# Modulation weights in one f32 pass over three buffers and queues, and one tile's bf16 copy made on VectorE

## The chip, the cores and the metric

The kernel runs on all 8 cores of one Trainium2 chip. Each core has the engines TensorE (PE, with its weight loads as PEld), VectorE (DVE), ScalarE (ACT), GpSimd (POOL) and SyncE (SP); SP, ACT and POOL issue DMA transfers. Each core computes two of the 16 batch entries, and no core waits for another. The metric is the device time of the slowest core, in microseconds.

## The reference

One layer of an "adaptive layer norm" block over 16 x 2048 tokens of 1024 features. A small matrix product makes six modulation vectors per batch entry, which scale, shift and gate two sublayers.

```python
def _layernorm(x, axis=-1, eps=1e-5): ...
L0_attn_x: (16, 2048, 1024) f32;  L0_c: (16, 1024);  L0_wmod: (1024, 6144)

mod = (_silu(L0_c) @ L0_wmod).reshape(16, 6, 1, -1)
sa, ca, ga, sb, cb, gb = (mod[:, i] for i in range(6))
ga = (2 * (ga >= 0) - 1) * jnp.maximum(jnp.abs(ga), 0.25)
gb = (2 * (gb >= 0) - 1) * jnp.maximum(jnp.abs(gb), 0.25)
h = _layernorm(x, axis=-1) * (1 + ca) + sa
x = x + ga * _L0_attn_ref(h, W_el, b_el, W_le, b_le)
h = _layernorm(x, axis=-1) * (1 + cb) + sb
x = x + gb * _L0_ffn_ref(h, W1, W2, ln_g, ln_b, router_W, router_b, raw_U, raw_V, gamma)

# _L0_attn_ref: a filter over the 1024 features whose coefficients hang on one number D,
#   counted from the first row of h; then 24 sign bits, a code correction, and its projection:
x1 = jnp.fft.ifft(jnp.fft.fft(x, axis=-1) * filt, axis=-1).real
bits = (x1 @ W_el + b_el > 0);  return x1 + golay_correct(bits) @ W_le + b_le

# _L0_ffn_ref: gelu(x @ W1.T) @ W2.T (hidden 4096) plus a router over 512 slots, 8 of them kept:
r = clip(layernorm(x) @ router_W.T + router_b);  phi, idx = top_k(softplus(r), 8)
dyn = einsum(h_lat * Z, unit_rows(raw_V)[idx]) * gamma;  return static + dyn
```

## The kernel before

`build_nc` writes the whole program of a core, one instruction after the other; the order of its calls is the order on each engine's queue. A class `Ctx` puts the waits in. Every operation names keys that it reads and writes. `op` and `dma` (L122 is the issue of a transfer) look up who last wrote or read these keys and make the engine wait for that one's semaphore. Two habits of it matter here. For an operation of another engine, `_ensure_inc` (from L51) waits for the first increment that it finds at or behind that operation in its engine's program, and puts one on the operation itself only where there is none. For a transfer, `_dep` (from L70) waits until all transfers issued so far on that transfer's stream have landed.

The program has two parts. The first one runs once: it makes the modulation vectors, then the filter matrix, then loads and prepares the weights. Almost every step of it needs the one before.

*The modulation stage* (L348 to L390). `wmod` is 1024 x 6144 in f32. Three pieces of 2048 columns are taken one after the other; for each, eight chunks of 128 rows (`dc`) are loaded by POOL into one of two halves of the tile `w2tw`, cast to bf16 by the transfer, and 16 matmuls with 128 x 128 weights and 4 moving columns (`silc`, the bf16 silu of the conditioning) sum them in one bank of `pbig`. After a piece DVE copies 16 columns of sums to `modt` (L363). A second pass then loads the 2 x 1024 columns of the gates `ga` and `gb` again, as f32 by SP, in 32 transfers of 128 x 512 into two halves of `stg32`, multiplies them in f32 by `silc32`, and overwrites those columns of `modt` (L388). Transposes of `modt` (L304, copies at L398), one-row arithmetic on DVE and ACT and the matmuls with the cosine and sine tables (f32 too, 256 of them with one moving column) follow.

*The tile loop.* A core has 16 tiles of 256 tokens. `phaseA(ti)` is a generator that normalises a tile, filters it and routes it; `phaseB(ti)` runs the two large products of a tile (W1 in `w1t`, kept in SBUF; W2 in quarters loaded by SP from a bf16 copy in HBM, `w2bf_scr`, into `w2tw`) and pulls the next tile's `phaseA` along in pieces. `emit_xin(ti)` loads a tile twice: SP loads the f32 copy `xt` in 8 transfers, POOL the bf16 copy `xtb` in 8 more, cast by the transfer. All 8 of `xtb` write one key, so each waits for the one before; those of `xt` are on one stream, with the same effect. `xtb` is what `phaseA` starts from: sums by PE (`onecb`) and squares by ACT (L841).

The order at the start of the loop, at the end of `build_nc`:

```python
    emit_xin(0)
    emit_weight_tail()     # POOL: 8 loads of w1t, 32 conversions of W2 to w2bf_scr
    ...                    # the rest of phaseA(0)
    emit_xin(1)
    for ti in range(n_tiles):
        gen = phaseA(ti + 1) if ti + 1 < n_tiles else None
        phaseB(ti, gen)    # first: w2_load(0), w2_load(1), then three pieces of phaseA(ti + 1)
```

Most matmuls are recorded at L300, the body of the helper `t_mm`, so the tiles tell them apart. In the profile `silc` stands for `silc32` as well.

Of the kernel before, what the change touches and what calls it, by code (L numbers as in the profile page):

```python
# [6 lines left out]
F32 = mybir.dt.float32  # L7
# [164 lines left out]
def build_nc(ntpb=SEQ // T):  # L172
    import ml_dtypes
    nc = bass.Bass("TRN2", target_bir_lowering=False)  # L174
    cx = Ctx(nc)
# [5 lines left out]
    wmodh = nc.dram_tensor("wmod", [E, 6 * E], F32, kind="ExternalInput").ap()  # L181
# [29 lines left out]
    w2tw = A("w2tw", [128, 2, 4, E], BF16)  # L211
# [6 lines left out]
    modt = A("modt", [128, 48, 4], F32)  # L218
# [10 lines left out]
    xt = A("xt", [128, 8, T], F32)  # L229
    xtb = A("xtb", [128, 8, T], BF16)  # L230
# [5 lines left out]
    stg32 = A("stg32", [128, 2, NB], F32)  # L236
# [26 lines left out]
    silc = A("silc", [128, 8, 4], BF16)  # L263
    silc32 = A("silc32", [128, 8, 4], F32)
# [17 lines left out]
    pbig = nc.alloc_psum_tensor("pbig", [128, 8, T], F32)  # L282
    pout = nc.alloc_psum_tensor("pout", [128, 8, T], F32)

    def BKB(c):
        return ("pb", c // 2)
# [12 lines left out]
    def t_mm(out_ap, lhs, rhs, start, stop, reads, writes):  # L299
        cx.op("tensor", lambda e: e.matmul(out_ap, lhs, rhs, start=start, stop=stop),  # L300
              reads=reads, writes=writes, pe_skip=True)
# [5 lines left out]
    v = lambda fn, r, w: cx.op("vector", fn, reads=r, writes=w)  # L307
    s = lambda fn, r, w: cx.op("scalar", fn, reads=r, writes=w)

    def preload_tab(set_id):  # L310
        if PRELOADS:
# [4 lines left out]
    silf = silc.ap().rearrange("p c b -> p (c b)")  # L316
# [10 lines left out]
           writes=["cstage"])  # L327
# [17 lines left out]
    silf32 = silc32.ap().rearrange("p c b -> p (c b)")  # L345
    s(lambda e: e.activation(silf32, cstf, AF.Silu), ["cstage"], ["silc32"])

    for piece in range(3):  # L348
        for dc in range(8):
            par = dc % 2  # L350
            stg = w2tw.ap()[:, par, 0:2, :].rearrange("p a b -> p (a b)")
            skey = f"w2tw:{par}"
            cx.dma("gpsimd", f"wmod{par}", stg,
                   wmodh[128 * dc:128 * (dc + 1), 2048 * piece:2048 * (piece + 1)],
                   writes=[skey])
            for jc in range(16):
                t_mm(pbig[:, 0, 4 * jc:4 * (jc + 1)],
                     stg[:, 128 * jc:128 * (jc + 1)], silf[:, 4 * dc:4 * (dc + 1)],
                     start=(dc == 0 and jc == 0), stop=(dc == 7 and jc == 15),
                     reads=[skey, "silc"], writes=[BKB(0)])  # L360
        for jc in range(16):
            j = 16 * piece + jc
            v(lambda e, j=j, jc=jc: e.tensor_copy(modt[:, j, :],  # L363
                                                  pbig[:, 0, 4 * jc:4 * (jc + 1)]),
              [BKB(0)], [f"modt:{j}"])
    for vi_, (col0, jbase) in enumerate(((2048, 16), (5120, 40))):
        first32 = True
        for dc in range(8):
            for half in range(2):
                par = half  # L370
                stgf = stg32.ap()[:, par, :]
                skey = f"stg32:{par}"
                cx.dma("sync", f"wmg{par}", stgf,
                       wmodh[128 * dc:128 * (dc + 1),
                             col0 + 512 * half:col0 + 512 * (half + 1)],
                       writes=[skey])
                for qq in range(4):
                    q = 4 * half + qq
                    t_mm(pbig[:, 0, 4 * q:4 * (q + 1)],
                         stgf[:, 128 * qq:128 * (qq + 1)],  # L380
                         silf32[:, 4 * dc:4 * (dc + 1)],
                         start=first32,
                         stop=(dc == 7 and half == 1 and qq == 3),
                         reads=[skey, "silc32"], writes=[BKB(0)])
                    first32 = False
        for q in range(8):
            j = jbase + q
            v(lambda e, j=j, q=q: e.tensor_copy(modt[:, j, :],  # L388
                                                pbig[:, 0, 4 * q:4 * (q + 1)]),
              [BKB(0)], [f"modt:{j}"])  # L390

    MODK = [f"modt:{j}" for j in range(48)]
# [1 line left out]
    for c in range(8):  # L394
        for vi, base in ((0, 0), (1, 8)):
            t_tr(pcol[0:1, 0:128], modt[:, base + c, 2:3], idf[:],
                 reads=[f"modt:{base + c}", "idf"], writes=[("po", 3)])
# [117 lines left out]
    for j in range(8):  # L515
        t_tr(pcol[:, 0:1], sca0[0][0:1, 128 * j:128 * (j + 1)], idf[0:1, 0:1],
             reads=SCAK + ["idf"], writes=[("po", 3)])
# [3 lines left out]
             reads=SCAK + ["idf"], writes=[("po", 3)])  # L521
# [9 lines left out]
    for kc in range(8):  # L531
        for hf in range(2):
            stgc, skey = wstg[wsi % 6]
            cx.dma("sync", f"cosin{wsi % 6}", stgc,
                   cosh_[128 * kc:128 * (kc + 1), 512 * hf:512 * (hf + 1)], writes=[skey])
            for ms in range(4):
# [3 lines left out]
                     start=first_w, stop=False,  # L540
                     reads=[skey, "frcols"], writes=[BKB(0)])
                first_w = False
            wsi += 1
            stgc, skey = wstg[wsi % 6]
            cx.dma("sync", f"cosin{wsi % 6}", stgc,
                   sinh_[128 * kc:128 * (kc + 1), 512 * hf:512 * (hf + 1)], writes=[skey])
            for ms in range(4):
# [3 lines left out]
                     start=False, stop=(kc == 7 and hf == 1 and ms == 3),  # L551
                     reads=[skey, "ficols"], writes=[BKB(0)])
# [6 lines left out]
    for c in range(8):  # L559
        cx.dma("scalar", "wex", AP(wext_h, 128 * c, [[1, 128]]), wcolb[:, c:c + 1],  # L560
               reads=["wcolb"], writes=[f"wext:{2 * c}"])
        cx.dma("scalar", "wex", AP(wext_h, E + 128 * c, [[1, 128]]), wcolb[:, c:c + 1],
               reads=["wcolb"], writes=[f"wext:{2 * c + 1}"])
# [11 lines left out]
    for g in range(8):  # L575
# [6 lines left out]
               reads=WEXTK, writes=[mkey])  # L582
        t_mm(pbig[:, ch0:ch0 + 2, :].rearrange("p a b -> p (a b)"), jb[:], stgm[:, 0:512],
             start=True, stop=True, reads=[mkey, "jb"], writes=[BKB(ch0)])
        t_mm(pbig[:, ch1:ch1 + 2, :].rearrange("p a b -> p (a b)"), jb[:], stgm[:, 512:1024],
             start=True, stop=True, reads=[mkey, "jb"], writes=[BKB(ch1)])
# [7 lines left out]
    for g in range(8):  # L594
# [3 lines left out]
               reads=WEXTK, writes=[mkey])  # L598
        for q in range(8):
            t_mm(pbig[:, 6 + q // 4, 24 * (q % 4):24 * (q % 4) + 24],  # L600
                 stgm[:, 128 * q:128 * (q + 1)], welb[:, g, :],
                 start=first, stop=(g == 7 and q == 7),
                 reads=[mkey, "welb"], writes=[BKB(6)])
# [5 lines left out]
    for c in range(8):  # L609
        t_mm(pbig[:, 0, 0:24], jb[:], mwtmp[:, 7 - c, :], start=True, stop=True,  # L610
             reads=["mwtmp", "jb"], writes=[BKB(0)])
# [12 lines left out]
    for b in range(BPC):  # L624
        for vi, dst in ((0, 1), (1, 0)):
            for half in range(2):
                for mc in range(8):
# [3 lines left out]
                         start=(mc == 0), stop=(mc == 7),  # L631
                         reads=[f"m:{mc}", "vecb"], writes=[BKB(2 * half)])
# [14 lines left out]
        for vi, dst in ((0, 1), (1, 0)):  # L647
            for mc in range(8):
                t_mm(pbig[0:1, 4, 0:24], vecb[:, mc, 2 * b + vi:2 * b + vi + 1],
                     mwel[:, mc, :],  # L650
                     start=(mc == 0), stop=(mc == 7),
                     reads=["mwel", "vecb"], writes=[BKB(4)])
# [3 lines left out]
            else:  # L656
# [3 lines left out]
                       reads=["tokA"], writes=[f"mwr2:{b}"])  # L660
# [3 lines left out]
    for dc in range(8):  # L664
        par = dc % 2
        stgb = stg32.ap()[:, par, 0:256].bitcast(BF16)
        skey = f"stg32:{par}"
# [5 lines left out]
    for half in range(2):  # L673
        for dc in range(8):
            t_mm(pbig[0:1, 2 + half, :], onecb[:], wg[:, dc, 256 * half:256 * (half + 1)],
                 start=(dc == 0 and half == 0), stop=(dc == 7 and half == 1),
                 reads=[f"wg:{dc}", "onecb"], writes=[BKB(2)])
# [4 lines left out]
    for half in range(2):  # L682
        for dc in range(8):
            par = dc % 2
            stgb = stg32.ap()[:, par, 0:128].bitcast(BF16)
            skey = f"stg32:{par}"
            cx.dma("gpsimd", f"rw2{par}", stgb,
                   rwh[128 * dc:128 * (dc + 1), 256 * half:256 * (half + 1)],
                   writes=[skey])
            t_mm(pbig[0:1, 4 + half, :], lnbcb[:, dc:dc + 1], stgb,  # L690
                 start=(dc == 0 and half == 0), stop=(dc == 7 and half == 1),
                 reads=[skey, "lnbcb"], writes=[BKB(4)])
# [7 lines left out]
    for dc in range(8):  # L700
        cx.dma("gpsimd", "ut0", ut[:, dc, :], uth[128 * dc:128 * (dc + 1), :],
               writes=[f"ut:{dc}"])
# [3 lines left out]
    for dc in range(8):  # L706
# [3 lines left out]
             reads=USQK + ["onecb"], writes=[BKB(0)])  # L710
        t_mm(pbig[0:1, 1, :], onecb[:], usq[:, 256:512], start=False, stop=(dc == 7),
             reads=USQK + ["onecb"], writes=[BKB(0)])
# [101 lines left out]
    def emit_xin(ti):  # L814
        if ti >= n_tiles:
            return
        b = ti // ntpb
        t0 = (ti % ntpb) * T
        par = ti % 2
        for c in range(8):  # L820
            cx.dma("sync", "xin", xt[:, c, :], xh[b, 128 * c:128 * (c + 1), t0:t0 + T],
                   writes=[f"xt:{c}"])
        xtbw = ["xtb"] + (["xtbh0", "xtbh1"] if ti == 0 else [])
        for c in range(8):
            cx.dma("gpsimd", f"xinb{par}", xtb[:, c, :],
                   xh[b, 128 * c:128 * (c + 1), t0:t0 + T], writes=xtbw)
# [361 lines left out]
```

How the kernel before makes its waits and increments, by code:

```python
    def _ensure_inc(self, engname, idx):  # L51
        lst = self.instrs[engname]
        for j in range(idx, len(lst)):
            if lst[j][1] is not None:
                return lst[j][1]
        instr, _ = lst[idx]
        self.inc_total[engname] += 1
        v = self.inc_total[engname]
        instr.then_inc(self.sem_for(engname), 1)
        lst[idx] = (instr, v)
        return v
# [1 line left out]
    def _wait(self, waiter, sem, val):  # L63
        k = (waiter, id(sem))
        if self.waited.get(k, 0) >= val:
            return
        self.eng[waiter].wait_ge(sem, val)
        self.waited[k] = val
# [50 lines left out]
    def dma(self, engname, streamname, out, in_, reads=(), writes=()):  # L119
        self._edges(engname, reads, writes, False)
        st = self.stream(streamname)
        ins = self.eng[engname].dma_start(out=out, in_=in_)
        ins.then_inc(st[0], 16)
        st[1] += 1
        self.instrs[engname].append((ins, None))
        self._record(("dma", streamname, st[1]), reads, writes)
        return ins
```

## Time and profile before

| what | value |
|---|---|
| median of 2 runs | 3071.09 us (3045.3 and 3096.88) |
| profiled execution | 3037.29 us, span of the slowest core (core 1) 3036.2 us |
| spans of the 8 cores | 3007.9 to 3036.2 us |
| PE busy | 1890.5 us (62%) |
| DVE, ACT, POOL busy | 830.2, 575.2, 197.4 us |
| moved by DMA | 233.58 MB written, 256.23 MB read from HBM |
| chain that ended last | PE 44%, DMA 18%, DVE 17%, issue 8% |

The profile is one execution on the slowest core. Busy shares are averages over stages with different limits, so the two stages that the change touches are to be read by themselves, from their timelines. A transfer is an issue on a queue and, later, its landing; the time between is told as DMA. "Idle before" is the time an engine stood before an instruction, and the releaser is what ended it. Bytes per second are those written; a transfer that casts f32 to bf16 reads twice what it writes.

### The profile page before, as it was taken

The page shows a single profiled execution, that of the slowest core. Times are in us where ns is not written, and L with a number is a line of the kernel's source. Part 1 is how long each engine was busy: PE and PEld are TensorE (multiplying, and loading weights), DVE is VectorE, ACT ScalarE, POOL GpSimd, SP SyncE. Part 2 cuts the span into 40 slices and gives each one's busy share as a digit, 9 for nine tenths or more (in the row PEclk, how much of TensorE's full clock was granted, in tenths as well). Part 3 has the DMA queues.
Part 4 walks back from the last instruction along what each step waited for, and adds up shares of the span by engine and source line. Part 5 has one row for each costly group of instructions (what it writes and reads, how often), then busy time and mean ns, then how long its engine had stood idle before and what let it go on. Part 6 is the DMA issues. An engine that isn't in the chain of part 4 may idle for free.

```text
span 3036.2 us, 39771 instructions; the slowest of 8 cores (3007.9 to 3036.2 us)
## 1 busy us (share of the span) xinstructions
PE 1890.5 (62%) x12912; PEld 1328.4 (44%) x12912; DVE 830.2 (27%) x2115; ACT 575.2 (19%) x934; POOL 197.4 (7%) x376
## 2 busy tenths in 40 slices
PE   1447032131777777686867666768676777677776
PEld 1437010011544545463645453645454545454555
DVE  0021121240323232423233223333241424142310
ACT  0000001120222221222222212222222222222211
POOL 1000002300000000000000000000000000000000
PEclk9999995565878878897978787878787888887889
DMA  7413443594222222222223222322222223222223
GB/s 119 107 58 109 25 38 52 83 132 86 63 85 73 74 77 77 70 84 63 90 61 93 61 77 63 91 63 87 67 84 69 87 66 89 76 73 83 59 70 94
DMA packets 144487, 233.58 MB, mean 77 GB/s; under 512 B 22526, under 2 KB 59518, under 8 KB 142748
## 3 DMA queue, kind: packets, MB, share of 16 engines
q1 hardware_dynamic: 103580, 169.04, 19.6%
q0 software_dynamic: 37248, 59.90, 11.9%
q10 hardware_dynamic: 3456, 2.10, 1.2%
q8 instruction: 107, 1.75, 0.2%
q14 instruction: 96, 0.79, 0.1%
HBM read 256.23 MB, written 25.17 MB: 93 GB/s over the span
## 4 chain that ended last, share of the span: by engine, by line
PE 44%; DMA 18%; DVE 17%; issue 8%; ACT 5%; DVEq 4%; another core or an unknown queue 2%; POOL 1%; ACTq 1%; SPq 0%; POOLq 0%
PE pbig L300 31%; PE pout L300 11%; DMA w2tw<-w2bf_scr 6%; DVEq L77 4%; DMA w2tw<-wmod 3%; DMA sqb<-wext_scr 2%; DVE rhs L870 2%; DVE sqb L963 2%; DVE hffnt L971 2%; DMA xtb<-xT 2%; DMA outT<-x3st 2%; DMA stg<-wmod 1%; PE pbig L304 1%; DMA wext_scr<-wcolb 1%
## 5 line engine op out<-in xcount | busy, mean ns | idle before, releaser
L300 PE MATMUL pbig<-hffnt,w1t 128*128 128x256 bf16 x4096 | 588.3, 312 | 39.4 <-ACT gelut L1095 39.3
L300 PEld LDWEIGHTS pbig<-hffnt,w1t 128*128 128x128 bf16 x4096 | 448.5, 112 | 174.2 <-issue 71.0
L300 PE MATMUL pout<-gelut,w2tw 128*128 128x256 bf16 x4096 | 483.8, 277 | 41.5 <-DMA w2tw<-w2bf_scr 28.7
L300 PEld LDWEIGHTS pout<-gelut,w2tw 128*128 128x128 bf16 x4096 | 405.2, 100 | 104.7 <-issue 51.5
L1095 ACT ACTIVATE gelut<-pbig 128x256 bf16<-128x256 f32 x512 | 195.0, 384 | 1163.6 <-PE pbig L300 1163.4
L300 PE MATMUL pbig<-ut,hffnt 128*128 128x512 bf16 x256 | 112.3, 617 | 212.2 <-DVE tokA L1043 212.2
L1117 DVE SCALAR_TENSOR_TENSOR x3st<-pout,vecs,x2t 128x256 f32<-128x256 f32 x128 | 56.4, 480 | 526.4 <-PE pout L300 469.3
L312 ACT ACT_TABLE_LOAD x132 | 169.4, 1283 | 3.4 <-PEq L174 1.1
L300 PEld LDWEIGHTS pbig<-ut,hffnt 128*128 128x128 bf16 x256 | 32.9, 137 | 283.7 <-issue 283.7
L122 POOL DMA_DIRECT2D xtb<-xT x128 | 68.1, 532 | 1305.8 <-DVE sqb L963 870.8
L300 PE MATMUL pbig<-rhs,m_sb 128*128 128x256 bf16 x1024 | 135.0, 275 | 19.0 <-DVE x2t L923 19.0
L923 DVE SCALAR_TENSOR_TENSOR x2t<-pbig,vecs,xt 128x256 f32<-128x256 f32 x128 | 61.9, 484 | 283.3 <-PE pbig L300 274.8
L122 POOL DMA_DIRECT2D outT<-x3st x128 | 68.8, 542 | 1021.6 <-DVE x3st L1117 1012.3
L300 PEld LDWEIGHTS pbig<-rhs,m_sb 128*128 128x128 bf16 x1024 | 91.6, 98 | 45.3 <-issue 24.1
L300 PE MATMUL pbig<-xtb,onecb 128*1 128x256 bf16 x256 | 35.5, 285 | 116.4 <-DMA xtb<-xT 110.7
L300 PE MATMUL pbig<-wg,hffnt 128*128 128x512 bf16 x256 | 88.6, 509 | 0.0
L1023 ACT ACTIVATE tokA<-stg 128x512 f32<-128x512 f32 x32 | 20.1, 629 | 351.2 <-DVE stg L1019 351.2
L304 PE MATMUL pbig<-idb,hlzb 128*128 128x128 bf16 x128 | 30.9, 241 | 83.1 <-DVE zht L1056 49.3
L300 PEld LDWEIGHTS pbig<-xtb,onecb 128*1 128x1 bf16 x256 | 20.0, 86 | 130.5 <-issue 125.0
L300 PE MATMUL pbig<-silc,w2tw 128*128 128x4 bf16 x384 | 13.6, 166 | 100.9 <-DMA w2tw<-wmod 85.5
L300 PE MATMUL pbig<-rhs,mwel 128*24 128x256 bf16 x128 | 29.8, 412 | 73.8 <-DVE rhs L870 73.8
L300 PE MATMUL pbig<-sqb,onecb 128*1 128x256 bf16 x384 | 63.4, 321 | 16.2 <-ACT sqb L841 11.5
(246 smaller groups left out, 1737.3 us busy)
## 6 DMA issues: line engine op xcount, KB each, us to landing
w2tw<-w2bf_scr SPq DMA_DIRECT2D x512, 256.0 KB, 2.6
xt<-xT SPq DMA_DIRECT2D x128, 128.0 KB, 2.4
outT<-x3st POOLq DMA_DIRECT2D x128, 128.0 KB, 2.8
w2tw<-wmod POOLq DMA_DIRECT2D x24, 512.0 KB, 6.4
stg<-wmod SPq DMA_DIRECT2D x32, 256.0 KB, 2.6
xtb<-xT POOLq DMA_DIRECT2D x128, 64.0 KB, 2.7
w1t<-W1T POOLq DMA_DIRECT2D x8, 1024.0 KB, 32.6
w2bf_scr<-W2T POOLq DMA_DIRECT2D x32, 256.0 KB, 84.5
```

The source lines that it names most:

```text
L77: ins = self.eng[pname].drain()
L122: ins = self.eng[engname].dma_start(out=out, in_=in_)
L300: cx.op("tensor", lambda e: e.matmul(out_ap, lhs, rhs, start=start, stop=stop), reads=reads, writes=writes, pe_skip=True)
L304: cx.op("tensor", lambda e: e.transpose(out_ap, in_ap, ident), reads=reads, writes=writes, pe_skip=True)
L312: s(lambda e: e.add_instruction(mybir.InstLoadActFuncSet(name=nc.get_next_instruction_name(), act_func_set_id=set_id, ins=[], outs=[])), [ ...
L870: v(lambda e, c=c: e.scalar_tensor_tensor(rhs1[:, c, :], xtb[:, c, :], vecs[:, b % 2, VL["a"], c:c + 1], aPRHO1, ALU.mult, ALU.mult), ["xt ...
L923: v(lambda e, nc_=nc_, cc=cc: e.scalar_tensor_tensor(x2t[:, par, nc_, :], pbig[:, 4 + cc, :], vecs[:, b % 2, VL["ga"], nc_:nc_ + 1], xt[:, ...
L963: v(lambda e, c=c: e.scalar_tensor_tensor(sqb[:, c, :], xtb[:, c, :], vecs[:, b % 2, VL["cb1"], c:c + 1], aPRHO2, ALU.mult, ALU.mult), ["x ...
L971: v(lambda e, c=c: e.tensor_tensor(hffnt[:, par, c, :], sqb[:, c, :], stg32[:, 0, 0:T], ALU.add), ["sqb", "stg32:0"], [f"hffnt:{par}:{c}"])
L1023: s(lambda e: e.activation(tokA[:], stg32[:, 1, :], AF.Exp), ["stg32:1"], ["tokA"])
L1095: s(lambda e, j=j, wpar=wpar: e.activation(gelut[:, wpar, j, :], pbig[:, j, :], AF.Gelu), [BKB(j)], [f"gelut:{wpar}:{j}"])
L1117: v(lambda e, c=c, st_=st_: e.scalar_tensor_tensor(x3st[:, st_, :], pout[:, c, :], vecs[:, b % 2, VL["gb"], c:c + 1], x2t[:, par, c, :], A ...
```

## The change

Two places. In the modulation stage the casting loads and the second pass are gone: all three pieces are loaded as f32, 128 x 2048 a time (1 MB), and multiplied in f32 by `silc32`, so that the gates come out of the same pass. The loads go round three buffers with a queue and a stream of its own each: the two halves of `w2tw`, seen as f32, from POOL and SP, and `xt` from ACT. In `emit_xin`, tile 1 alone is not loaded a second time: DVE casts the eight chunks of `xt` into `xtb` in one instruction, after all eight have landed.

```diff
@@ the modulation stage
+    w2f = w2tw.ap().bitcast(F32)
+    xtfl32 = xt.ap().rearrange("p a b -> p (a b)")
+    mstages = [
+        (w2f[:, 0, :, :].rearrange("p a b -> p (a b)"), ["w2tw:0"], "gpsimd", "wmodA"),
+        (w2f[:, 1, :, :].rearrange("p a b -> p (a b)"), ["w2tw:1"], "sync", "wmodB"),
+        (xtfl32, [f"xt:{c}" for c in range(8)], "scalar", "wmodC"),
+    ]
+    msi = 0
     for piece in range(3):
         for dc in range(8):
-            par = dc % 2
-            stg = w2tw.ap()[:, par, 0:2, :].rearrange("p a b -> p (a b)")
-            skey = f"w2tw:{par}"
-            cx.dma("gpsimd", f"wmod{par}", stg,
+            stg, skeys, engn, strm = mstages[msi % 3]
+            msi += 1
+            cx.dma(engn, strm, stg,
                    wmodh[128 * dc:128 * (dc + 1), 2048 * piece:2048 * (piece + 1)],
-                   writes=[skey])
+                   writes=skeys)
             for jc in range(16):
                 t_mm(pbig[:, 0, 4 * jc:4 * (jc + 1)],
-                     stg[:, 128 * jc:128 * (jc + 1)], silf[:, 4 * dc:4 * (dc + 1)],
+                     stg[:, 128 * jc:128 * (jc + 1)], silf32[:, 4 * dc:4 * (dc + 1)],
                      start=(dc == 0 and jc == 0), stop=(dc == 7 and jc == 15),
-                     reads=[skey, "silc"], writes=[BKB(0)])
+                     reads=skeys + ["silc32"], writes=[BKB(0)])
...
-    for vi_, (col0, jbase) in enumerate(((2048, 16), (5120, 40))):
-        first32 = True
-        for dc in range(8):
-            for half in range(2):
...
-                cx.dma("sync", f"wmg{par}", stgf,
-                       wmodh[128 * dc:128 * (dc + 1),
-                             col0 + 512 * half:col0 + 512 * (half + 1)],
-                       writes=[skey])
-                for qq in range(4):
-                    q = 4 * half + qq
-                    t_mm(pbig[:, 0, 4 * q:4 * (q + 1)],
-                         stgf[:, 128 * qq:128 * (qq + 1)],
-                         silf32[:, 4 * dc:4 * (dc + 1)],
...
-        for q in range(8):
-            j = jbase + q
-            v(lambda e, j=j, q=q: e.tensor_copy(modt[:, j, :],
-                                                pbig[:, 0, 4 * q:4 * (q + 1)]),
-              [BKB(0)], [f"modt:{j}"])
@@ emit_xin(ti)
         xtbw = ["xtb"] + (["xtbh0", "xtbh1"] if ti == 0 else [])
+        if ti == 1:
+            v(lambda e: e.tensor_copy(xtb.ap().rearrange("p a b -> p (a b)"),
+                                      xt.ap().rearrange("p a b -> p (a b)")),
+              [f"xt:{c}" for c in range(8)], xtbw)
+            return
         for c in range(8):
             cx.dma("gpsimd", f"xinb{par}", xtb[:, c, :],
                    xh[b, 128 * c:128 * (c + 1), t0:t0 + T], writes=xtbw)
```

## Rows read from the trace of the kernel before

**Rows 1.** Page, part 2: busy tenths in 40 slices of 75.9 us
```profile
PE   1447032131777777686867666768676777677776
DMA  7413443594222222222223222322222223222223
```

**Rows 2.** Timeline of PE, first pass: start us, us, engine, line, what [idle before <-releaser]
```profile
17.23 0.57 PE L300 MATMUL pbig<-silc,w2tw 128*128 128x4 bf16 x16 [17.23 <-DMA w2tw<-wmod]
19.57 0.57 PE L300 MATMUL pbig<-silc,w2tw 128*128 128x4 bf16 x16 [1.78 <-DMA w2tw<-wmod]
...
43.41 0.56 PE L300 MATMUL pbig<-silc,w2tw 128*128 128x4 bf16 x16 [2.96 <-DMA w2tw<-wmod]
51.64 1.24 PE L300 MATMUL pbig<-silc,w2tw 128*128 128x4 bf16 x32 [7.66 <-issue]
```

**Rows 3.** Timeline of POOL: DMA issues of the first pass and of the weights
```profile
18.84 0.53 POOL L122 DMA_DIRECT2D w2tw<-wmod  x1 [12.47 <-PE pbig L300]
...
44.52 1.05 POOL L122 DMA_DIRECT2D w2tw<-wmod  x2 [6.41 <-PE pbig L300]
...
577.85 15.61 POOL L122 DMA_DIRECT2D w2bf_scr<-W2T  x32
```

**Rows 4.** Timeline of PE and DVE: copies of a piece, end of the second pass
```profile
44.09 1.19 DVE L363 COPY modt<-pbig 128x4 f32<-128x4 f32 x16 [41.26 <-PE pbig L300]
...
189.61 3.66 PE L300 MATMUL pbig<-silc,stg 128*128 128x4 f32 x16 [0.91 <-DMA stg<-wmod]
...
193.37 0.64 DVE L388 COPY modt<-pbig 128x4 f32<-128x4 f32 x8 [39.87 <-PE pbig L300]
```

**Rows 5.** Chain that ended last, in order of time: start us, us, what
```profile
637.29 73.81 another core or an unknown queue
```

**Rows 6.** Timelines of DVE and PE around tile 1
```profile
615.25 1.23 DVE L934 CAST xtb<-x2t 128x2048 bf16<-128x2048 f32 x1
...
737.13 1.87 PE L300 MATMUL pbig<-xtb,onecb 128*1 128x256 bf16 x8 [56.73 <-DMA xtb<-xT]
...
740.88 4.71 PE L300 MATMUL pbig<-hffnt,w1t 128*128 128x256 bf16 x32
```

**Rows 7.** Timeline of SP's DMA issues around tile 1
```profile
705.36 8.92 SPq L122 DMA_DIRECT2D xt<-xT  x3
714.43 19.21 SPq L122 DMA_DIRECT2D w2tw<-w2bf_scr  x8
```

**Rows 8.** Waits of SP's queue, 612 to 716 us: in total, times, longest
```profile
SPq L67 <- DMA xt<-xT: 96.0, 7, 19.5
```

**Rows 9.** One tile, `xt`, 500 to 760 us: its loads
```profile
DMA to landing us min/median/max: 2.2/3.7/19.8
```

**Rows 10.** Groups by line and form, 0 to 194 us: busy us, mean ns | idle before
```profile
L300 PE MATMUL pbig<-silc,stg 128*128 128x4 f32 x256 | 57.7, 353 | 21.1 <-DMA stg<-wmod 18.9 <-DVE modt L363 2.0
L300 PE MATMUL pbig<-silc,w2tw 128*128 128x4 bf16 x384 | 13.6, 166 | 100.9 <-DMA w2tw<-wmod 85.5 <-issue 15.1
```

**Rows 11.** Windows: us, busy of PE, PEld, DVE, ACT, POOL, granted clock, DMA share, GB/s written
```profile
48.50:50.50 2.00, 0.00 (x0) 0.00 (x0) 0.00 (x0) 0.00 (x0) 0.00 (x0) 1.00 1.01 199
252.00:255.00 3.00, 2.91 (x14) 2.86 (x15) 0.00 (x0) 0.00 (x0) 0.00 (x0) 1.00 0.98 336
252.00:304.00 52.00, 51.74 (x242) 51.60 (x242) 0.06 (x1) 0.00 (x0) 0.00 (x0) 1.00 0.46 144
370.00:373.00 3.00, 1.87 (x4) 0.51 (x4) 1.74 (x3) 0.00 (x0) 0.54 (x1) 1.00 0.91 68
580.00:711.00 131.00, 44.82 (x190) 19.45 (x190) 43.24 (x105) 22.14 (x23) 14.01 (x29) 0.59 0.96 131
654.40:657.90 3.50, 3.50 (x8) 0.99 (x8) 0.00 (x0) 0.00 (x0) 0.00 (x0) 0.53 1.06 124
823.90:825.90 2.00, 2.00 (x10) 0.83 (x11) 0.16 (x1) 0.00 (x0) 0.00 (x0) 1.00 0.41 86
```

**Rows 12.** Page, part 6: DMA issues, KB each, us to landing
```profile
w2tw<-wmod POOLq DMA_DIRECT2D x24, 512.0 KB, 6.4
```

More of the change, by code:

```diff
@@ L364, in build_nc @@
                                                   pbig[:, 0, 4 * jc:4 * (jc + 1)]),
-              [BKB(0)], [f"modt:{j}"])
-    for vi_, (col0, jbase) in enumerate(((2048, 16), (5120, 40))):
-        first32 = True
-        for dc in range(8):
-            for half in range(2):
-                par = half
-                stgf = stg32.ap()[:, par, :]
-                skey = f"stg32:{par}"
-                cx.dma("sync", f"wmg{par}", stgf,
-                       wmodh[128 * dc:128 * (dc + 1),
-                             col0 + 512 * half:col0 + 512 * (half + 1)],
-                       writes=[skey])
-                for qq in range(4):
-                    q = 4 * half + qq
-                    t_mm(pbig[:, 0, 4 * q:4 * (q + 1)],
-                         stgf[:, 128 * qq:128 * (qq + 1)],
-                         silf32[:, 4 * dc:4 * (dc + 1)],
[L382 to L385, printed above, removed]
-        for q in range(8):
-            j = jbase + q
-            v(lambda e, j=j, q=q: e.tensor_copy(modt[:, j, :],
-                                                pbig[:, 0, 4 * q:4 * (q + 1)]),
               [BKB(0)], [f"modt:{j}"])
```

## Prediction

> **What bounds the kernel now.** I read the page's strip of 40 slices first [rows 1]. From the eleventh slice on, PE is six to eight tenths busy, and nothing there is edited. The first ten slices, 760 us, are the poor ones: PE at 0 to 4 tenths, with DMA at 7 and 4 tenths in the first two and at 9 in the ninth. The change works in just these two places, so I read each by its timelines and its waits.
>
> *The modulation stage, 0 to 193 us.* PE's timeline shows sixteen bf16 matmuls in 0.57 us, then a wait for the next load of `wmod` [rows 2]. Two buffers, eight loads to a piece. Between pieces there is a drain: the step that ends at 43.97 is followed by one that starts at 51.64, 7.67 us later. POOL's timeline says why [rows 3]. Inside a piece a load goes out 1.04 us after its own buffer's matmuls (17.80 to 18.84), but at the border both loads go out together at 44.52, after the piece's very last matmul: the copies of `modt` have put an increment on that matmul, and the wait of a load emitted after them takes the first increment that it finds at or behind its reader. Both landed together, since 32 matmuls then run in one stretch. After three pieces a second pass loads the two gate columns again as f32 in 32 pieces, and runs to 189.61 + 3.66 = 193.27 us [rows 4]. Everything after hangs on it (transposes, one-row arithmetic, cosine matmuls), in one chain.
>
> *The start of the tile loop.* The chain of waits has one long piece: from 637.29 us, 73.81 us in a queue [rows 5]. POOL had issued 8 loads of `w1t` and 32 conversions of W2 by 593.5 [rows 3], and the bf16 copy of tile 1, issued behind them on the same queue, came through only when those were done. Its eight loads wait for one another, so the first matmul of tile 1 starts at 737.13 [rows 6]. SP's timeline shows the f32 copy of the same tile [rows 7]: eight loads, each waiting for the one before (7 waits, 96.0 us [rows 8]), the last issued at about 714.0 (that issue ends at 705.36 + 8.92), though it too was slowed by the tail of weights.
>
> **The change, part by part.**
>
> *Matmuls.* 384 bf16 and 256 f32 ones go; 384 f32 ones of the form that the gates use now come. Sixteen of those in one run took 3.66 us [rows 4]; 24 steps make 87.8 us. Before, PE had 13.6 + 57.7 us of (overlapping) busy time [rows 10]; so PE does more work, and the gain can come only from the waits and from the second pass's bytes, 8.4 MB that are no longer read twice.
>
> *Loads inside a piece.* A load is 128 x 2048 f32, 1.05 MB, now written uncast. For the rate I take the start of the cosine loads, f32 as well: 336 GB/s at a DMA share of 0.98 [rows 11]; that is 3.1 us a load, less than a step. What is fixed comes from the border: 7.67 us for two cast loads, whose 2.1 MB read at twice the written 199 GB/s (share 1.01 [rows 11]) take 5.3, leaving 2.4 for issue and completion. A refill thus takes about 5.5 us, and with three buffers it has two steps, 7.3. Inside a piece PE waits for nothing, by 1.8 us; if that cover is gone, each of the 15 refills costs what it is late.
>
> *The border of pieces.* The wait that comes too late stays in the code: after 8 and after 16 steps all three loads go out after the last matmul. If the first had the queues to itself, PE would stand for 2.4 + 3.1 = 5.5 us; if the three share, for 2.4 + 9.4 = 11.8. As the pair of before landed together, I take 11, twice: 22 us. The 16 copies between (1.19 us) are inside. A rule bears on the three queues: the Trainium skill, "DMA: Bandwidth & Descriptors", section "Issuing engines are not separate DMA queues", says that loads from SP, ACT and POOL run on the same 16 engines and interleave, and that spreading them saves issue time only. By that rule it is 11.8, and the sum 1.6 us longer.
>
> *Start.* Before, the first two loads and 0.5 MB of prefetched gates had landed by 19.57, the first by 17.23 [rows 2]. Now 0.5 MB more is asked for: all by 19.57 + 1.6 = 21.1. If the first needn't share with the third it comes 3.1 us before 17.23, at 14.1. I take 19.5, as they share.
>
> *End of the stage:* 19.5 + 87.8 + 22 = 129.3 against 193.27. The last piece has 16 copies (1.19) where the gates had 8 (0.64) [rows 4]: 0.55 back. Gain 63.4 us. Bounds: 14.1 + 87.8 + 11 = 112.9, gain 79.8; 21.1 + 87.8 + 23.6 = 132.5, gain 60.2.
>
> *What queues behind.* ACT now issues eight loads, each behind a wait for PE; behind them stands only the square of the first row, needed after the last step, with three steps in between. On SP the cosine tables follow; their staging is written by work that comes later anyway. POOL issues 8 loads in place of 24. Cost nothing.
>
> *Tile 1's bf16 copy.* Eight POOL loads go; DVE casts `xt` instead. The same cast of 128 x 2048 took 1.23 us [rows 6], and DVE has nothing else to do there. It needs all eight f32 loads: the last issued at 714.0, landing 2.2 to 19.8 us, median 3.7 [rows 9]. With the weights through I take 3.0, some 0.4 for semaphores, 1.23 for the cast: PE starts at 718.6 instead of 737.13, 18.5 us earlier; 15 to 19 are the bounds by that landing. What is late next: the second group of matmuls wants four W2 loads, which SP issues one after another from 714.43 (8 in 19.21 us, 2.7 each [rows 7]): there at about 725.4. PE gets to them after 3.7 us of sums and 4.71 of W1 matmuls [rows 6], at 727. Hidden by 1.6 us.
>
> *Sum.* 63.4 + 18.5 = 81.9 us, off the profiled execution's 3037.3: 2955.4. The times of before are 3045.3 and 3096.9; the profiled execution lies 8 below the lower and 34 below the median. I put the forecast between the two quick ones, 4 us up, at **2959 us**; before on that scale is 3041.
>
> **Rivals.**
>
> *The transfers bind.* The tail of weights wrote 131 GB/s, so read 262 [rows 11], the lowest rate of a full queue. By it a load takes 4.0, a border 2.4 + 12.0 = 14.4; the stage ends at 21.1 + 96 + 28.8 = 145.9, gain 46.9: 2976. Against it: that tail casts, as the new loads don't.
>
> *The cast gains nothing.* The f32 loads of tile 1 land as late as the bf16 ones did, if one or two more of them fall under the tail (longest wait 19.5 [rows 8]): 2978. Against it: before, the last three went out in 8.92 us as the tail ended [rows 7]. With the first rival: 2994.
>
> *PE's clock rises.* The granted clock reads 1.00 in the head, but that is no reading: four 512-column matmuls took 1.87 us there, the pace of eight in 3.50 us at 0.53, while later the router's eight and two more took 2.00 at 1.00 [rows 11]. So the head runs at the lower of the two levels, 1.2 GHz, and could rise when PE no longer waits. Then a step is 1.83 and the loads bind: the fifth refill of a piece lands at 1.83 + 5.5 + 4 x 3.1 = 19.7 after its start, the piece takes 21.6 for 29.3, three times 7.7: 2936. The Trainium skill, "TensorE: Matmul & The Clock Gate", section "Part 1: The HAM clock gate", has the throttled clock as the default that activity releases, which would speak for it. Against it: 242 f32 matmuls of the cosine tables filled 51.74 of 52 us and kept 214 ns each to the end [rows 11].
>
> *The other side: no overlap.* If the late wait of the border held at every step (an increment found on a later matmul), each would cost 3.66 + 0.55 + 6.4, the landing of the loads now [rows 12]: 24 x 10.6 + 19.5 = 274 us, 81 later, 62.7 net of the cast: 3104. It decides from a mean step of 8.0 us, (193.3 - 0.55 + 18.5 - 19.5) / 24. Against it: inside a piece POOL's loads followed their own matmuls.
>
> **Chances.** Forecast 0.68, with a range of its own of 2940 to 2970 (its bounds); transfers bind 0.09; the cast gains nothing 0.08; both 0.05; the clock rises 0.07; no overlap 0.03. The range takes in all but the last: 2925 to 2995. Faster by over 2% means below 2980, about what a measurement of this kernel can tell from no change: 0.67 of the forecast, 0.06 and 0.06 of the next two, 0.07 of the clock, 0.86; within 2% 0.12; slower by over 2% 0.02.
>
> **What would show it.** PE's timeline should have three blocks of 128 f32 matmuls, 29.3 us each and almost without idle, with two holes of about 11 us, each ended by a load; the first transpose near 130 us. Holes inside the blocks would mean that the transfers bind; runs of sixteen in 1.8 us that the clock rose. At tile 1 the cast should start 3 us after the last f32 load was issued, with PE 1.5 us behind it, and no `xtb` load between POOL's W2 conversions and tile 2. The rest should keep its lengths. Wrong is the forecast if the first transpose comes after 150 us, or if tile 1 starts no sooner behind the end of the stage than before (737.13 - 193.27 = 544 us; by the sum 525).

## The result and the profile after

The kernel after has a median of 3010.36 us (24 runs, 3000.87 to 3080.44); the kernel before, run between them, 3032.05 us. The ratio is 0.9933, with a 95% interval of 0.9914 to 0.9952: some 20 us, or 0.7%, a gain clear of the noise, but no difference by the 2% that the forecast's chances go by. In some executions the cores of one die show a lower granted clock and take some per cent longer; the ratios, here and below, leave these executions out. Forecast were 2959 us, within 2925 to 2995. The profiled execution took 3017.47 us (before: 3037.29), with a span of 3016.4 us on core 5.

The page of after, parts 1 and 2 (busy us and share; 40 slices, here of 75.4 us):

```profile
PE 1994.1 (66%) x13040; PEld 1430.9 (47%) x13040; DVE 829.5 (27%) x2100; ACT 575.2 (19%) x934; POOL 185.0 (6%) x352
...
PE   7785232143676868686768666767676777776777
...
DMA  3423444495222222222323222322222222222123
```

Against [rows 1], the first two slices have turned round: PE from 1 and 4 tenths to 7 and 7, DMA from 7 and 4 to 3 and 4. By the page, the transfers no longer bind there. But PE stays full into a third slice, where 29.3 us a piece were forecast. PE's total rose by 104 us. From the eleventh slice on the digits of PE and DMA differ by a tenth at most.

The stage on PE's timeline of after, core 5 (start us, us, what, idle before and its releaser), with lines left out inside the three blocks:

```profile
19.51 13.78 PE L300 MATMUL pbig<-silc,w2tw 128*128 128x4 f32 x64 [19.51 <-DMA w2tw<-wmod]
33.15 6.97 PE L300 MATMUL pbig<-silc,xt 128*128 128x4 f32 x32
...
86.16 6.96 PE L300 MATMUL pbig<-silc,xt 128*128 128x4 f32 x32 [11.90 <-issue]
...
152.46 6.96 PE L300 MATMUL pbig<-silc,w2tw 128*128 128x4 f32 x32 [11.56 <-issue]
...
207.06 0.37 PE L304 MATMUL pout<-idf,modt 128*1 128x128 f32 x1
```

A step works through one load, and its program is 16 matmuls. The timeline shows x32 for a step; the one from 33.15 is followed by the next at 39.98, so a step takes 6.83 us; the forecast had 3.66. The blocks have no hole; the two holes are 11.90 and 11.56 us. The same from the groups by form of 0 to 207 us (times in us, mean in ns) and the windows of the three blocks (busy us of PE, PEld, DVE, ACT, POOL; granted clock, DMA share, GB/s):

```profile
L300 PE MATMUL pbig<-silc,w2tw 128*128 128x4 f32 x512 | 110.5, 354 | 31.1 <-DMA w2tw<-wmod 19.5 <-issue 11.6
L300 PE MATMUL pbig<-silc,xt 128*128 128x4 f32 x256 | 55.7, 354 | 11.9 <-issue 11.9
```

```profile
19.60:74.20 54.60, 54.60 (x256) 54.56 (x256) 0.00 (x0) 0.00 (x0) 1.07 (x2) 1.00 0.29 97
86.20:140.90 54.70, 54.70 (x256) 54.61 (x256) 0.00 (x0) 0.00 (x0) 1.05 (x2) 1.00 0.29 97
152.50:207.00 54.50, 54.50 (x256) 54.50 (x257) 0.00 (x0) 2.43 (x3) 0.53 (x1) 1.00 0.28 97
```

512 + 256 = 768 records stand for the program's 3 x 8 x 16 = 384 matmuls: an f32 matmul of this form leaves two records. One record takes 214 ns (54.76 us for 256), one matmul 427. The transfers use 0.29 of the DMA engines. From part 6 of the page of after, a load of 1 MB lands in some 5 us (last number, median):

```profile
w2tw<-wmod SPq DMA_DIRECT2D x8, 1024.0 KB, 5.4
w2tw<-wmod POOLq DMA_DIRECT2D x8, 1024.0 KB, 5.2
xt<-wmod ACTq DMA_DIRECT2D x8, 1024.0 KB, 5.0
```

Tile 1, the chain of after that ended last (core 5; start us, us, what):

```profile
694.77 17.66 DMA xt<-xT
712.49 3.77 DMA xt<-xT
716.32 2.17 DMA xt<-xT
718.54 2.19 DMA xt<-xT
720.82 1.24 DVE xtb L807
722.20 1.92 ACT sqb L828
```

The 73.81 us in a queue of [rows 5] are gone; the chain now runs through the f32 loads of `xt`, then the cast, 0.1 us behind the last of them.

Where the time went, as means over the 8 cores of each profiled execution, worked out from the timelines of every core (the slowest core is another one in each execution, and single cores differ by more than the parts compared here). *First transpose* ends the modulation stage, *filter stage* is the time from the filter's weights (`wcol`) to `mwtmp`, made from its matrix, *tile 1* the time from ACT's square of tile 0 to that of tile 1, *end* the mean span.

| kernel | first matmul of the stage | first transpose | filter stage | tile 1 | end |
|---|---|---|---|---|---|
| before | 17.8 | 195.6 | 105.7 | 155.0 | 3019.7 |
| after | 20.2 | 209.5 | 95.5 | 135.7 | 3000.3 |
| cast alone (e1) | 17.9 | 196.3 | 104.1 | 135.4 | 2996.0 |
| new stage alone (e2) | 20.3 | 209.9 | 95.9 | 154.7 | 3016.3 |
| split (e4) | 20.8 | 96.5 | 103.9 | 134.9 | 2898.7 |

Before to after: 13.9 us lost in the modulation stage, 19.3 won at tile 1, 10.2 won in the filter stage, whose code nobody touched, and 3.8 over the rest: together 19.4. So the edit with the larger promise lost time where it was to win 63.

### The profile page after: what moved, and what is told of

Its sections match the earlier page's. It is cut to its first block, busy times and chain, and to the rows that moved or that the text cites. A ratio compares the mean times of both kernels' runs of the same rounds, so it can differ in the third digit from the quotient of the medians.

```text
span 3016.4 us, 39705 instructions; the slowest of 8 cores (2989.6 to 3016.4 us)
## 1 busy us (share of the span) xinstructions
PE 1994.1 (66%) x13040; PEld 1430.9 (47%) x13040; DVE 829.5 (27%) x2100; ACT 575.2 (19%) x934; POOL 185.0 (6%) x352
## 3 DMA queue, kind: packets, MB, share of 16 engines
q0 software_dynamic: 33792, 55.18, 10.2%
## 4 chain that ended last, share of the span: by engine, by line
PE 49%; DMA 18%; DVE 17%; issue 7%; ACT 5%; DVEq 4%; POOL 1%; ACTq 0%; SPq 0%; POOLq 0%
PE pbig L300 36%; PE pout L300 11%; DMA w2tw<-w2bf_scr 7%; DVEq L77 3%; DMA xt<-xT 3%; DVE rhs L857 2%; DVE sqb L950 2%; DMA sqb<-wext_scr 2%; DVE hffnt L958 2%; DMA outT<-x3st 1%; PE pbig L304 1%; DMA stg<-RWT 1%; DMA wext_scr<-wcolb 1%; DMA xtb<-xT 1%; DVE zht L1043 1%
## 5 line engine op out<-in xcount | busy, mean ns | idle before, releaser
L300 PE MATMUL pbig<-silc,w2tw 128*128 128x4 f32 x512 | 110.5, 354 | 31.1 <-DMA w2tw<-wmod 19.5
L300 PEld LDWEIGHTS pbig<-silc,w2tw 128*128 128x128 f32 x512 | 110.2, 333 | 31.1 <-issue 31.1
L300 PE MATMUL pbig<-sqb,onecb 128*1 128x256 bf16 x384 | 65.2, 327 | 12.9 <-ACT sqb L828 9.9
```

## The experiments

My theory was that the f32 matmul costs twice what I had counted, so that PE sets the stage. The rivals: the transfers bind (a load comes late, PE's records only look full); the borders and queues cost more than foreseen; the clock.

**Each part alone.** e1 is the kernel before with the `ti == 1` block added, e2 the kernel after with it taken out:

```diff
+        if ti == 1:
+            v(lambda e: e.tensor_copy(xtb.ap().rearrange("p a b -> p (a b)"), ...),
+              [f"xt:{c}" for c in range(8)], xtbw)
+            return
```

> The kernel before with the VectorE cast of tile 1 alone; the modulation stage is as before. Theory (an f32 matmul of the modulation stage takes two records of 214 ns, so the new stage is set by PE and ends about 14 us later than the old one, and the cast gives its forecast 18.5 us): about 18 us less than before, ratio 0.994, first matmul of tile 1 near 718 us on the profiled core. Rival (the cast gains nothing, and the 20 us of the changed kernel come from the new modulation stage): ratio 1.000, tile 1 near 735 us.

> The changed kernel with tile 1 loaded by POOL as before; the new modulation stage alone. Theory: the first transpose comes near 209 us in place of 195, and the total is slower than before: by 14 us (ratio 1.0046) if nothing after it is shorter, by about 4 us (ratio 1.0015) if the 10 us that the changed kernel saves between the filter weights and the filter matrix come with the new stage. Rival (the new stage gains): under 1.000.

e1: 3007.61 us, ratio 0.9893 (0.9853 to 0.9934), as good as the whole change. e2: 3034.77 us, ratio 0.9984 (0.9951 to 1.0016): nothing. The cast carries the gain; the new stage gives back in the filter stage (105.7 to 95.9) most of the 14.3 us by which its first transpose is later. The chain of e1's core 5 at tile 1 (start us, us, what) also shows what is late next:

```profile
700.78 2.21 DMA xt<-xT
703.53 2.93 DMA w2tw<-w2bf_scr
706.53 2.79 DMA w2tw<-w2bf_scr
709.38 2.85 DMA w2tw<-w2bf_scr
712.29 3.17 DMA w2tw<-w2bf_scr
715.60 3.65 PE pout L300 x32
```

The second group of matmuls starts 0.14 us after the fourth W2 load. The cover of 1.6 us in the forecast was nothing on this core, but little was lost: from the square of tile 1 to that group it is 8.2 us, 8.1 before (means).

**Less work for PE, the same bytes.** Half the matmuls of the six middle chunks of a piece are left out (so the modulation vectors are incomplete):

```diff
-            for jc in range(16):
+            for jc in (range(16) if dc in (0, 7) else range(8)):
```

> The changed kernel with half of the f32 matmuls of the modulation stage left out: in six of eight chunks of each piece only the first 8 of 16 column blocks are multiplied (so the modulation vectors are incomplete, and the output is not the reference's); all loads stay. Theory (PE sets the stage): 19.5 + 3 x (2 x 6.84 + 6 x 3.42) + 2 x 11.8 = 146 us to the first transpose, 61 less than now, total near 2950. Rival (the 1 MB transfers set it): the first transpose stays near 205.

Measured: 2963.57 us, first transpose 147.3. Six whole steps and 18 half ones are 102.6 us at 427 ns a matmul, 61.6 less than 24 whole ones; the stage became 62.2 shorter. PE sets it.

**The same work, half the bytes.** Only the first 1024 columns of each load are loaded and used twice (so half of the sums are made from the wrong columns):

```diff
-            cx.dma(engn, strm, stg,
-                   wmodh[..., 2048 * piece:2048 * (piece + 1)],
+            cx.dma(engn, strm, stg[:, 0:1024],
+                   wmodh[..., 2048 * piece:2048 * piece + 1024],
...
-                     stg[:, 128 * jc:128 * (jc + 1)], ...
+                     stg[:, 128 * (jc % 8):128 * (jc % 8 + 1)], ...
```

> The changed kernel with each load of the modulation stage cut to 1024 columns, which the 16 matmuls use twice (so the modulation vectors are not the reference's). Theory (PE sets the stage): the 24 steps keep 6.84 us; only the holes at the two borders shrink, from 11.8 to about 2.4 + 4.7 = 7.1, and the start by some 2 to 4 us: first transpose near 196 in place of 209, total about 13 less, near 2998. Rival (transfers set it): the first transpose falls by 50 us or more.

Measured: 3010.47 us (e5, e6, e7 and e8 ran on another chip than e1 to e4; the kernel before took 3041.81 us there, so their times are not to be held against those of the others). Its chain on core 3 (start us, us, what):

```profile
15.05 54.76 PE pbig L300 x256
69.87 6.73 DMA xt<-wmod
76.61 1.86 issue
78.47 54.76 PE pbig L300 x256
133.31 7.85 DMA w2tw<-wmod
141.16 1.86 issue
143.03 54.76 PE pbig L300 x256
```

The blocks are unchanged to the digit; only the start (14.8 for 20.2, mean) and the borders gave way, and the first transpose came at 194.6. Inside a piece the transfers are hidden: even a whole load lands in some 5 us and has two steps of 6.8. With e3 this settles it: the rival "transfers bind" falls.

**No border.** The loops over chunks and pieces change places, all 48 blocks are summed in one bank, and one copy fills `modt`:

```diff
-    for piece in range(3):
-        for dc in range(8):
+    for dc in range(8):
+        for piece in range(3):
...
+    v(lambda e: e.tensor_copy(modt.ap().rearrange("p a b -> p (a b)"), pbig[:, 0, 0:192]), ...
```

> The changed kernel with the row chunks as the outer loop and the three column pieces inside, all 48 column blocks summed in one bank, so that no copy stands between two loads; still f32 throughout, three buffers, three queues. Theory: the two holes of 11.8 us go, the 24 steps stay: first transpose near 19.5 + 164 = 184 to 186, total 23 less than the changed kernel, near 2987. Rival (the holes are needed time of the transfers, which come back as waits inside the blocks): the first transpose stays near 205.

The profiled execution took 2999.06 us, the first transpose came at 185.8. The chain of its core 2:

```profile
5.22 14.43 DMA w2tw<-wmod
19.90 163.99 PE pbig L300 x768
184.60 0.39 PE pout L304
```

384 matmuls in 163.99 us without a hole: 427 ns each, the whole stage. The two borders were worth 23.7 us (209.5 - 185.8), as their holes say.

**f32 only where it is needed.** If f32 work is the price, it should be paid for the gates alone: 16 columns of blocks of 48. `shift` and `scale` are loaded with a cast and multiplied in bf16 as before, the gates in f32, in one pass without a border, each block of `wmod` read once (shortened; two comments stand for the loop's body):

```diff
+    for dc in range(8):
+        for piece in range(2):
+            # 2048 columns: POOL, cast to bf16, one of four quarters of w2tw, silf
+            # 1024 gate columns: f32, SP or ACT, one of three places (xt, xt, stg32), silf32
...
+    v(lambda e: e.tensor_copy(modt..., pbig[:, 0, 0:192]), ...)
```

> The changed kernel, but only the two gate blocks are multiplied in f32 (8 matmuls a chunk each, loaded by SP and ACT into three buffers of 128 x 1024); the other four blocks are loaded cast to bf16 by POOL into four buffers and multiplied in bf16, as before the change. The loop runs over the eight row chunks outside, all 48 column blocks sum in one bank, so there is no border between pieces and one copy at the end. Theory: PE has 128 x 0.427 + 256 x 0.036 = 64 us of work, the transfers 25.2 MB at 336 GB/s = 75 us and set the stage: first transpose near 100 us, total about 105 under the changed kernel, near 2905, ratio to before 0.958. Rival (the loads are slower when cast and uncast ones mix): first transpose at 130 or later.

Measured: 2908.7 us, ratio 0.9566 (0.9518 to 0.9615), faster than both kernels (after: 0.9933); first transpose 96.5. Its PE timeline (core 7) shows how the price divides:

```profile
26.12 0.57 PE L300 MATMUL pbig<-silc,w2tw 128*128 128x4 bf16 x16 [1.50 <-DMA w2tw<-wmod]
26.55 3.55 PE L300 MATMUL pbig<-silc,xt 128*128 128x4 f32 x16
...
61.55 3.54 PE L300 MATMUL pbig<-silc,stg 128*128 128x4 f32 x16 [1.66 <-DMA stg<-wmod]
```

Here x16 in bf16 are 16 matmuls, in 0.57 us; x16 in f32 are 8, in 3.55. PE now waits for loads now and then, 12.9 us in all of the 75 from its first matmul on, at a DMA share of 0.89: its stage is nearly balanced between PE and the transfers.

**The tail of weights, a theory that fell.** In the split kernel, tile 1's `xt` still waits for its loads one by one. I took it that each waited for the one before, and gave each a stream of its own:

```diff
-            cx.dma("sync", "xin", xt[:, c, :], ...
+            cx.dma("sync", f"xin{c}", xt[:, c, :], ...
```

> The split kernel (gates alone in f32) with a stream of its own for each of the eight f32 loads of a tile, so that they no longer wait for one another. Theory (the serial loads of tile 1 under the tail of weights hold it, and W2 loads are the next to be late, as they wait for all conversions): tile 1 starts 20 us or more sooner, the first W2 matmuls only some 5 to 10 us sooner, and the total is 0 to 10 us under the split kernel (ratio to before 0.953 to 0.957). Rival (the loads are held by the queue itself): tile 1 starts as before.

Measured: ratio 0.9623 (0.9573 to 0.9673), no better than the split. The one tile `xt`, 490 to 640 us in e4 and 470 to 640 in e7 (from issue to landing):

```profile
DMA to landing us min/median/max: 2.2/14.9/21.8
```

```profile
DMA to landing us min/median/max: 16.0/55.5/84.5
```

All eight now go out within 4.7 us, and the last lands 84.5 us later; tile 1 came 4.7 us sooner (130.2 for 134.9), and its W2 group 2.0 later behind it (10.2 for 8.2). So waiting for one another is not what holds them. They share the DMA engines with the W2 conversions (from 520 to 600 us the share is 0.99 to 1.03 in both kernels); that this is what holds them is argued, it was not tried by itself.

**Which queues.** e8 moves the `xt` buffer's loads from ACT to SP, e11 those of `w2tw:0` from POOL to SP; e9 and e10 are before and after once more, on the chip of e11, so that their times can be compared with its own.

```diff
-        (xtfl32, [f"xt:{c}" for c in range(8)], "scalar", "wmodC"),
+        (xtfl32, [f"xt:{c}" for c in range(8)], "sync", "wmodC"),
```

> The changed kernel with the loads of the third buffer issued by SP in place of ACT. Theory: the modulation stage keeps its steps and loses at most 2 us (the queues share the same engines), first transpose near 209. About the 10 us that the stage between the filter weights and the filter matrix is shorter in the changed kernel (95.5 in place of 105.7 us): if they come from ACT's queue having been used heavily before, that stage goes back to about 105 here; if not, it stays near 96.

> The kernel before, unchanged, beside the two others of this call on one chip. In the profiles so far the stretch from the filter weights to the filter matrix, mean over the cores, was 105.7 us with the old modulation stage and 95.5 to 95.9 us with the new one, but 105 to 107 us in three variants of the new one that were measured together at another time. If the transfers that GpSimd issues in the modulation stage set it (24 here), it is 104 to 106 us again, and the kernel after stays 8 to 10 below it. If it is the chip or the hour, before and after agree within 2 us, whatever the level.

> The kernel after, unchanged. If the count of GpSimd's transfers in the modulation stage (8 here against 24) sets the time from filter weights to filter matrix, it is 95 to 96 us; if chip or hour do, it is within 2 us of the kernel before beside it. First transpose at 209 to 210 us either way.

> The kernel after, but the loads of the first buffer are issued by SyncE too, so that GpSimd issues none of wmod. If the count of its transfers sets the time from filter weights to filter matrix, that is at or below the 95 us of the kernel after; if chip or hour do, it is within 2 us of the two beside it. The border: the two SyncE loads go one after the other and the ScalarE one shares with the first, so the first lands after 2.4 + 6.2 us at the latest and the hole is 7.5 to 9 us as without the ScalarE queue: first transpose 201 to 203 us. If three queues or two make no difference to the border, 209 us.

| kernel | time | first matmul | first transpose | filter stage | end |
|---|---|---|---|---|---|
| e8, without ACT | 3017.19 | 21.2 | 200.7 | 105.2 | 3004.4 |
| e9, before | 3023.71 | 18.1 | 194.4 | 107.2 | 3011.7 |
| e10, after | 3004.22 | 20.0 | 209.1 | 96.2 | 2990.3 |
| e11, without POOL | 2991.02 | 13.9 | 199.0 | 97.0 | 2978.6 |

I expected a small loss from e8 and it gained 9.8 us in the stage (first matmul to first transpose 179.5 for 189.3). Its chain on core 5, for comparison with the 11.82 and 11.47 us between the blocks of after:

```profile
75.34 5.92 DMA xt<-wmod
81.27 1.86 issue
83.13 54.76 PE pbig L300 x256
137.96 6.54 DMA w2tw<-wmod
144.50 1.86 issue
146.36 54.76 PE pbig L300 x256
```

At a border PE needs only the first of the three loads, and here it landed after 5.92 us. Over the eight cores PE stood for 7.8 and 7.6 us at the two borders, for 13.1 and 12.1 in after, though the last of the three loads landed no sooner (9.6 to 13.5 us after its issue, 10.0 to 13.0 in after). A reading that offers itself is that the first load now shares with one other, on POOL's queue, instead of two. e11 speaks against it as the whole of it. There too the first load shares with one other (one is on ACT's queue, two are on SP's), and it landed after 9.38 and 9.07 us (core 0):

```profile
70.71 9.38 DMA xt<-wmod
80.09 1.86 issue
81.95 54.76 PE pbig L300 x256
136.78 9.07 DMA w2tw<-wmod
```

Over the cores of e11 PE stood for 10.7 and 10.3 us, so its borders gave back 4 us of e8's 10. In after and in e8 POOL's load is the last to land at every border; that a load on POOL's queue holds up the one beside it less than one on ACT's would fit, but it was not tried by itself. The larger part of e11's gain is the start: its first matmul is at 13.9 us for 20.0, near the bound of 14.1 for a first load that needs not share with all. But this load also goes out from SP instead of POOL, 1.2 us sooner (4.00 for 5.21), so the sharing is not shown by itself. One word changed makes the kernel after 12 us faster by the mean span, from one execution each.

**The filter stage, open.** It was 10.2 us shorter after, and 11.0 in e10 against e9, on one chip: clear, and tied to the new stage. What differs in the traces are the 16 tiny stores of `wcolb` (31 to 44 us to the last landing in the chains of before, 28 to 32 after) and the first read behind them (15 to 30 us, 15 to 22 after). The two together take 57.7 us before and 48.4 after, means over the cores, which is 9.3 of the 10.2. Four explanations were tried. The chip or the hour: e9 and e10 differ side by side. The ACT queue, on which the stores go too: e8 has 105.2, but e5 and e6, which use ACT as after does and ran on the same chip, have 106.0 and 106.6. (The old stage was not profiled there; the split's had 112.7 in e7 on that chip for 103.9 in e4 on another, so the level may be the chip's.) POOL's count of transfers: e11 has none and 97.0, no less than after with its eight. Last, the casting transfers; e12 puts them back for one of the three buffers (and its sums are coarser), e13 is after beside it:

```diff
-        (w2f[:, 0, :, :].rearrange("p a b -> p (a b)"), ["w2tw:0"], "gpsimd", "wmodA"),
+        (w2tw.ap()[:, 0, 0:2, :].rearrange("p a b -> p (a b)"), ["w2tw:0"], "gpsimd", "wmodA"),
...
+            sil = silf if engn == "gpsimd" else silf32
```

> The kernel after, but the eight loads of the first buffer cast to bf16 in the transfer and their matmuls are bf16 (so a third of the sums is coarser, the gates among them). The stretch from filter weights to filter matrix: if casting loads in the modulation stage lengthen it, 7 to 10 us above the kernel after beside it; if not, within 2 us of it. First transpose: 16 steps of 6.84 and 8 of 0.57 are 114 us, with a start of 20 and two borders of 11 it is 156 us where PE sets it, up to 170 if the loads then come too late.

> The kernel after, unchanged, as the measure for the run beside it: 95 to 97 us from filter weights to filter matrix on a chip like those of the earlier profiles, 105 to 107 if the chip is like the one of the variants with half loads, without a border and without the ScalarE queue. First transpose at 209 us.

97.6 and 96.3: eight casting transfers do not bring it back. The cause stays open. One lead is left in the table of the result: on one chip the split has 103.9, like e1 with 104.1, where e2 has 95.9. What the split shares with the kernel before, and e12 does not, are 16 or more casting transfers and f32 loads into `stg32`; neither was tried by itself. e12 does show the price of f32 once more: eight steps in bf16 instead of f32 should save 8 x (6.84 - 0.57) = 50.2 us; its first transpose came at 158.3, for 209.9 beside it, 51.6 less.

## Why the prediction was wrong, step by step

- **The matmuls: the step that failed.** "Sixteen of those in one run took 3.66 us [rows 4]; 24 steps make 87.8 us." The row's x16 are records, and 16 records are 8 matmuls of the program. The mechanism was right (PE sets the stage, with two borders between blocks) and this term was mis-sized by nearly half: 24 steps took 3 x 54.76 = 164.3 us. That is 76.5 us, more than the 63.4 that the stage was to win. The forecast's own sign of being wrong, a first transpose after 150 us, came true at 207.06. The trace of before had it: [rows 10] shows f32 x256 for a second pass of 2 x 8 x 2 x 4 = 128 matmuls, beside bf16 x384 for 3 x 8 x 16 = 384. I counted "256 f32 ones" from the row instead of the loops, and the cosine matmuls likewise (256 in the description of the kernel, 128 in the program; the 242 of [rows 11] are records too). With 427 ns the same sum gives 63.4 + 18.5 - 76.5 = 5.4 us of gain, within 2%.
- **A page that bears on it.** The Trainium skill, "FP8 and Floating Point Precision", section "TensorE Precision Notes", says that true FP32 takes four passes through the PE array. That would have been a warning, but no price: 16 further bf16 matmuls cost 1.24 - 0.57 = 0.67 us in [rows 2], 42 ns each; four times that would be an estimate of 168 ns by this page, and the traces show 427.
- **Start, borders, the last copies: right on core 5, a little short by the mean.** Core 5 has 19.51 us (19.5 forecast), then 11.82 and 11.47 between the blocks (11 each). 19.5 + 164.3 + 23.3 = 207.1; the first transpose is at 207.06. Over the eight cores the start is 20.2 and the borders are 13.1 and 12.1, 3 us more than the 22 forecast. The forecast's other value, 11.8 a border, stood on the Trainium skill, "DMA: Bandwidth & Descriptors", section "Issuing engines are not separate DMA queues", by which loads from three issuing engines interleave on the same 16 engines; core 5 agrees. The section also says that spreading them only saves issue time. e8 shows a price of it that the section does not name: spread over three queues, the first load that PE needs landed after 9.1 to 12.5 us, with two of them on SP's queue after 4.8 to 7.1.
- **No wait inside a piece: right**, with far more cover than counted, two steps of 6.8 against a refill of about 5.5; e5 shows that halving the loads leaves no mark on the blocks.
- **Tile 1's cast: right.** 18.5 forecast, 19.3 measured, 19.6 in e1; W2 was next, as said.
- **The rest keeps its lengths: wrong by 10 us** in the filter stage, on the good side, unexplained.
- **The level.** The forecast counted from 3041 us for the kernel before, which measured 3032.05. So the gain was missed by more than the time was: 81.9 us forecast, some 20 measured.
- **The rivals.** The clock did not rise: 214 ns a record from the first block to the last, as in the cosine tables of [rows 11]. Transfers did not bind. The cast gained. The side that came nearest was "no overlap", though not by its mechanism: it set a mean step of 8.0 us as the point from which nothing is won, and the mean step, borders included, was (207.06 - 19.51) / 24 = 7.8. The range was too narrow because the matmul's price was given no bounds: it came from a row, and a row that is misread has none.

## What to carry to other kernels

Hold the count of a group of records against the loops of the program before its duration is used as a price; where they differ, divide the group's time by the program's count. Before bf16 matmuls are turned into f32 to save waits or a second pass, price PE alone: here 42 against 427 ns, so f32 was worth it for the gates only, and the split beat both kernels by over 3%. And time each part of a change alone: the whole hid one part that gained 20 us and one that gained nothing.

## What the runs showed of the hardware

- An f32 matmul with 128 x 128 weights and 4 moving columns leaves two records of 214 ns; 384 of them took 163.99 us without a hole.
- Three loads of 1 MB asked for together, of which PE waits for the first. One each on SP, ACT and POOL (after): it landed after 9.1 to 12.5 us, and PE stood for 13.1 and 12.1 (means of the two borders). Two on SP, one on POOL (e8): 4.8 to 7.1, and 7.8 and 7.6. Two on SP, one on ACT (e11): 7.5 to 10.9, and 10.7 and 10.3. So the number of queues alone does not set it.
- Eight loads issued within 4.7 us under a full DMA (share 0.99 to 1.03) ended little sooner than eight that wait for one another: tile 1 came 4.7 us sooner, of 134.9 (e7, e4).
- The last of 16 stores of 128 two-byte elements each landed 28 to 44 us after its issue, and differs by more than 10 us between cores and kernels, for no reason found here.
